# A graph layer on one core: larger column transfers, six degree buffers, and PSUM banks dealt out anew

### What is the reference?

```python
# x: 8192 x 128, adj: 8192 x 8192, weight: 128 x 128, all float32
degree = jnp.sum(adj, axis=1)
d_is = degree ** (-0.5)
normalized_adj = d_is[:, None] * adj * d_is[None, :]
support = x @ weight
out = normalized_adj @ support
x = _layernorm(x + out, axis=-1)      # eps 1e-5
```

### What was edited?

The number of buffers for degree pieces goes from 4 to 6 (each 128 x 1024 float32), and seven blocks rather than six of row 0 are loaded in column form for its degree. A block is loaded by one DMA of 1 MB in place of two of 512 KB. Six output rows rather than four are resident; the banks of `support` and `deg_ps` are gone, and both use the two rotating banks in turn with the folds. The order of the rows in a stage is altered so that three resident rows come last, and the others are spread. The splits go from 64 to 68, with other counts by stage, and twelve rather than ten half buffers hold the high parts. The loads of `x_t` and `x_n` and the stores stand in the list that the plan simulates; the times that the plan assumes are altered in places.

```diff
-NATURAL = 4
+NATURAL = 6
...
-EXTRA = 6
-RESIDENT = (3, 7, 11, 15)
+EXTRA = 7
+RESIDENT = (3, 7, 11, 13, 14, 15)
 ROTATING = 2
 RESULTS = 4
 XG = 4
 
 FIRST_SPLIT = 7
-SPLITS = {7: 4, 8: 5, 9: 5, 10: 7, 11: 8, 12: 9, 13: 12, 14: 12, 15: 2}
+SPLITS = {7: 4, 8: 6, 9: 8, 10: 7, 11: 8, 12: 8, 13: 12, 14: 11, 15: 4}
 SPLIT_AT = {k: [2 + 12 * n // count for n in range(count)] for k, count in SPLITS.items()}
-HALVES_FROM = [FIRST_SPLIT] * 4 + [12] * 4 + [11] * 2
+HALVES_FROM = [FIRST_SPLIT] * 4 + [12] * 6 + [11] * 2
...
-    return there + [i for i in ((k + 1 + m) % S for m in range(S)) if i not in there]
+    rest = [i for i in ((k + 1 + m) % S for m in range(S)) if i not in there]
+    if k == S - 1:
+        return there + rest
+    held = [i for i in rest if i in RESIDENT]
+    order = there + [i for i in rest if i not in RESIDENT]
+    for n, i in enumerate(held[:-1 - TAIL]):
+        order.insert(len(there) + 2 + 3 * n, i)
+    return order + held[-1 - TAIL:]
...
+    out = [("xt", 0)] + [("kept", 0, j) for j in kept(0)]
+    out += [("extra", 0, 1 + near(0) + n) for n in range(EXTRA)]
...
+        if k < LAST:
+            out.insert(out.index(("stream", k, S // 2)), ("xt", k + 1))
+    for g in range(XG):
+        out.insert(out.index(("stream", LAST - 1, S - TAIL - XG + g)), ("x", g))
+    for p in range(S):
+        q = p + RING + 4
+        out.insert(out.index(("stream", LAST, q)) + 1 if q < S else len(out), ("store", p))
...
+BANK_USES = [("support", 0), ("parts", 0)]
+for step in range(S):
+    for at in range(S):
+        if not is_resident(step, at):
+            BANK_USES.append(("fold", step, at))
+        if at == PREPARE_AT and step < LAST:
+            BANK_USES += [("support", step + 1), ("parts", step + 1)]
+BANK_USE = {use: n for n, use in enumerate(BANK_USES)}
...
-                for h in range(H):
-                    sp.dma_start(stream[:, q % RING, h * H:h * H + H, :], block_t[:, h * H:h * H + H, :])\
-                        .then_inc(stream_loaded[q % RING], 16)
+                sp.dma_start(stream[:, q % RING, :, :], block_t).then_inc(stream_loaded[q % RING], 16)
...
-                for h in range(H):
-                    sp.dma_start(cache[:, at, h * H:h * H + H, :], adj_t[j, r, :, h * H:h * H + H, :])\
-                        .then_inc(kept_loaded[at], 16)
+                sp.dma_start(cache[:, at, :, :], adj_t[j, r]).then_inc(kept_loaded[at], 16)
...
+            def wait_bank(*use):
+
+                if BANK_USE[use] < ROTATING:
+                    return
+                what, *before = BANK_USES[BANK_USE[use] - ROTATING]
+                if what == "fold":
+                    pe.wait_ge(chunk_folded, FOLD_AT[tuple(before)] + 1)
+                if what == "support":
+                    pe.wait_ge(scaled_ready, B * (before[0] + 1))
+                if what == "parts":
+                    pe.wait_ge(degree_ready, before[0] + 1)
```

More of the change, by code:

```diff
@@ L53, in rows_of @@
     there = [i for i in range(k, -1, -1) if k - i <= near(i)]
-    return there + [i for i in ((k + 1 + m) % S for m in range(S)) if i not in there]
+    rest = [i for i in ((k + 1 + m) % S for m in range(S)) if i not in there]
[6 more added lines that the diff above has]
+    return order + held[-1 - TAIL:]
 ROWS = [rows_of(k) for k in range(S)]
 CACHED = [sum(i <= k <= i + near(i) for i in range(S)) for k in range(S)]
-LAST = S - 1
 def is_split(k, pos):
@@ L92, in load_order @@
 def load_order():
-    out = [("kept", 0, j) for j in kept(0)] + [("extra", 0, 1 + near(0) + n) for n in range(EXTRA)]
+    out = [("xt", 0)] + [("kept", 0, j) for j in kept(0)]
+    out += [("extra", 0, 1 + near(0) + n) for n in range(EXTRA)]
     for k in range(S):
@@ L102, in load_order @@
         out += streams[-TAIL:]
+        if k < LAST:
[5 more added lines that the diff above has]
+        out.insert(out.index(("stream", LAST, q)) + 1 if q < S else len(out), ("store", p))
     return out
+LAST = S - 1
 LOADS = load_order()
-RINGED = [load for load in LOADS if load[0] != "kept"]
+RINGED = [load for load in LOADS if load[0] in ("stream", "extra")]
 RING_AT = {load: q for q, load in enumerate(RINGED)}
@@ L125 @@
 KEPT_AT, KEPT_LAST = kept_places()
+IDLE = [s for s in range(KEPT_SLOTS) if KEPT_LAST[s][1] < LAST]
+IDLE_AFTER = max((("kept", *KEPT_LAST[s]) for s in IDLE), key=lambda load: (load[2], ROWS[load[2]].index(load[1])))
 def half_places():
@@ L141 @@
 HALF_AT = half_places()
-HALF_FREED = [("parts", 7)] * 4 + [("degree", 12)] * 4 + [("parts", 11)] * 2
+HALF_FREED = [("parts", 7)] * 4 + [("degree", 12)] * 6 + [("parts", 11)] * 2
 FOLDS = [(k, pos) for k in range(S) for pos in range(S) if not is_resident(k, pos)]
 FOLD_AT = {fold: n for n, fold in enumerate(FOLDS)}
+BANK_USES = [("support", 0), ("parts", 0)]
[6 more added lines that the diff above has]
+BANK_USE = {use: n for n, use in enumerate(BANK_USES)}
 COPIES = [pos for pos in range(S) if is_resident(LAST, pos)]
@@ L159, in plan @@
     highs, lows = [], []
-    for n, load in enumerate(LOADS):
+    for load in LOADS:
+        if load[0] == "xt":
+            task(load, "SP", 0.25, [("support", load[1] - 1)] if load[1] else [])
+        if load[0] == "x":
+            task(load, "SP", 1.0, [("free", *IDLE_AFTER)])
+        if load[0] == "store":
+            task(load, "SP", 0.25, [("norm", load[1])])
+        if len(load) < 3:
+            continue
         kind, a, b = load
@@ L188, in plan, with bank_free @@
              16.0 * (r - 1) + 11.0 * n / len(FAR[r]), 0.1)
+    def bank_free(*use):
+        if BANK_USE[use] < ROTATING:
+            return []
+        before = BANK_USES[BANK_USE[use] - ROTATING]
+        return [{"support": ("scale", before[1]), "parts": ("degree", before[1])}.get(before[0], before)]
     def prepare(r):
-        pe.append(task(("support", r), "PE", 1.0))
-        pe.append(task(("parts", r), "PE", 0.95, row_sums[r]))
+        pe.append(task(("support", r), "PE", 1.0, [("xt", r)] + bank_free("support", r)))
+        pe.append(task(("parts", r), "PE", 0.95, row_sums[r] + bank_free("parts", r)))
         task(("degree", r), "DVE", 0.35, [("parts", r)] + [("far", z) for z in
              range(FAR_BEFORE[r], FAR_BEFORE[r + 1])], -1000.0 + r)
-        task(("power", r), "POOL", 1.0, [("degree", r)])
+        task(("power", r), "POOL", 1.5, [("degree", r)])
         task(("scale", r), "ACT", 1.9 if r in SPLIT_AT else 1.3, [("power", r), ("support", r)],
@@ L200, in turn @@
         done = ("copy", p) if is_resident(LAST, p) else ("fold", LAST, p)
-        pe.append(task(("turn", p), "PE", 0.62, [done] + ([("ln", p - 2)] if p >= 2 else [])))
+        pe.append(task(("turn", p), "PE", 0.5, [done] + ([("ln", p - 2)] if p >= 2 else [])))
     prepare(0)
@@ L206, in plan @@
             load = ("stream", k, pos) if pos >= CACHED[k] else ("kept", ROWS[k][pos], k)
-            n = FOLD_AT.get((k, pos), -1)
-            begin = [load, ("scale", k)] + ([("fold", *FOLDS[n - ROTATING])] if n >= ROTATING else [])
+            begin = [load, ("scale", k)]
+            if not is_resident(k, pos):
+                begin += bank_free("fold", k, pos)
             at = 16.0 * k + pos
@@ L238, in plan @@
                     turn(pos - 1)
-                task(("ln", pos), "DVE", 2.7, [("turn", pos)] + ([("norm", pos - 2)] if pos >= 2 else []),
-                     at + 2.5)
+                task(("ln", pos), "DVE", 2.5, [("turn", pos), ("x", pos // B)] +
+                     ([("norm", pos - 2)] if pos >= 2 else []), at + 2.5)
+                stored = [("store", pos - RESULTS)] if pos >= RESULTS else []
                 task(("root", pos), "POOL", 1.0, [("ln", pos)])
                 task(("shift", pos), "DVE", 0.2, [("root", pos)], at + 2.6)
-                task(("norm", pos), "ACT", 1.7, [("shift", pos)], at + 3)
+                task(("norm", pos), "ACT", 1.7, [("shift", pos)] + stored, at + 3)
             if pos == PREPARE_AT and k < LAST:
@@ L282, in plan @@
             queue = sent["SP"] if (turn_of % 2 or not sent["FAR"]) and sent["SP"] else sent["FAR"]
-            packet = 0.0625 / H if queue is sent["SP"] else 0.0625 * FAR_W / 4
+            packet = 0.0625 if queue is sent["SP"] else 0.0625 * FAR_W / 4
             queue[0][1] -= packet
@@ L379, in gnn_layernorm, with support, deg_ps @@
         y = row_acc_new[:, 2:4, :].rearrange("p a (b f) -> p a b f", b=B)
[L382 to L385, removed]
+        result = cache[:, IDLE[XG], :, :].rearrange("p a (b f) -> p a b f", b=B)
         def x_res(p):
-            return cache[:, idle[p // B], p % B, :].rearrange("p (b f) -> p b f", b=B)
+            return cache[:, IDLE[p // B], p % B, :].rearrange("p (b f) -> p b f", b=B)
         prod = psum("prod", [P, ROTATING, C])
         resident = psum("resident", [P, len(RESIDENT), C])
-        support = psum("support", [P, B, F])
-        deg_ps = psum("deg_ps", [P, B, F])
+        def support(r):
```

(56 more changed lines are left out.)

### Where does the old version spend its time?

How to read it: one execution, slowest core, us unless ns; L and a number is a source line. 1 busy time by engine, 2 the same in 40 slices (tenths; PEclk the granted TensorE clock), 3 DMA queues, 4 the chain that set the end, 5 groups by cost and what they waited for, 6 DMA issues and landing times.

```text
span 1026.3 us, 9125 instructions
## 1 busy us (share of the span) xinstructions
PE 900.6 (88%) x2624; PEld 476.0 (46%) x2624; DVE 745.0 (73%) x1097; ACT 367.9 (36%) x638; POOL 47.0 (5%) x40
## 2 busy tenths in 40 slices
PE   0087796796997999899999999999999999999795
PEld 0043342342442444344455555546566657776452
DVE  2555675776876768577798798787797989884576
ACT  3334244243142332404043332423241554642244
POOL 0000000000000000000000000000000000000122
PEclk9998898999999999899999999999999999999898
DMA  9999999999999999999999999998989798969492
GB/s 353 408 408 408 408 409 408 408 407 408 408 409 408 393 408 408 408 397 391 402 362 407 372 383 330 408 328 289 388 308 368 239 373 300 353 220 414 149 322 82
DMA packets 107329, 370.83 MB, mean 361 GB/s; under 512 B 11920, under 2 KB 12048, under 8 KB 106768
## 3 DMA queue, kind: packets, MB, share of 16 engines
q1 hardware_dynamic: 80784, 287.41, 73.4%
q10 hardware_dynamic: 26496, 82.85, 20.6%
HBM read 366.02 MB, written 4.19 MB: 361 GB/s over the span
## 4 chain that ended last, share of the span: by engine, by line
PE 53%; DMA 12%; DVE 4%; issue 2%; ACT 1%; SPq 0%; POOL 0%; DVEq 0%; ACTq 0%
PE prod L678 28%; DMA stream<-adj_t 10%; PE resident L678 8%; PE prod L692 4%; PE prod L694 3%; PE prod L696 3%; DMA cache<-adj_t 3%; PE resident L692 1%; PE resident L694 1%; PE resident L696 1%; PE support L649 1%; PE deg_ps L656 1%; DVE pair_sum L757 1%; DVE out_acc L786 1%; DVE stream_lo L804 0%
## 5 line engine op out<-in xcount | busy, mean ns | idle before, releaser
L678 PE MATMUL prod<-stream,scaled 128*128 128x512 f32 x920 | 422.8, 608 | 39.4 <-DMA stream<-adj_t 34.0
L575 ACT ACTIVATE natural<-natural 128x1024 f32<-128x1024 f32 (+1 forms) x184 | 172.0, 936 | 365.3 <-DMA natural<-adj_n 217.0
L678 PEld LDWEIGHTS prod<-stream,scaled 128*128 128x128 f32 x920 | 175.9, 195 | 255.7 <-issue 237.7
L757 DVE TENSOR_TENSOR pair_sum<-stream 128x1024 f32<-128x1024 f32 x126 | 153.8, 1221 | 83.4 <-DMA stream<-adj_t 81.6
L602 ACT ACTIVATE hi<-stream 128x1024 fp32r<-128x1024 f32 x104 | 106.0, 1052 | 161.2 <-DMA stream<-adj_t 119.7
L786 DVE TENSOR_TENSOR out_acc<-prod,out_acc 128x512 f32<-128x512 f32 x168 | 114.8, 685 | 61.5 <-PE prod L678 52.0
L678 PE MATMUL resident<-stream,scaled 128*128 128x512 f32 x304 | 139.5, 600 | 9.0 <-DMA stream<-adj_t 9.0
L804 DVE TENSOR_TENSOR stream_lo<-stream,hi 128x1024 fp32r<-128x1024 f32 x104 | 124.0, 1217 | 24.2 <-ACT hi L602 24.2
L765 DVE TENSOR_TENSOR quad_sum<-pair_sum 128x512 f32<-128x512 f32 x161 | 111.4, 692 | 16.9 <-DVE row_acc_old L737 0.5
L678 PE MATMUL prod<-cache,scaled 128*128 128x512 f32 x240 | 107.9, 600 | 4.1 <-ACT scaled L587 4.1
L757 DVE TENSOR_TENSOR pair_sum<-cache 128x1024 f32<-128x1024 f32 x51 | 62.2, 1219 | 45.2 <-DMA cache<-adj_t 45.0
(11 more groups left out here) (56 smaller groups left out, 573.6 us busy)
## 6 DMA issues: line engine op xcount, KB each, us to landing
stream<-adj_t SPq DMA_DIRECT2D x422, 512.0 KB, 9.0
natural<-adj_n ACTq DMA_DIRECT2D x132, 512.0 KB, 7.6
cache<-adj_t SPq DMA_DIRECT2D x102, 512.0 KB, 10.8
natural<-adj_n ACTq DMA_DIRECT2D x52, 256.0 KB, 6.4
xt<-x_t SPq DMA_DIRECT2D x16, 256.0 KB, 7.3
cache<-x_n SPq DMA_DIRECT2D x4, 1024.0 KB, 11.9
out<-cache SPq DMA_DIRECT2D x16, 256.0 KB, 4.4
w_sb<-weight SPq DMA_DIRECT2D x1, 64.0 KB, 3.3
```

The costliest lines, as they stand in the source:

```text
L575: nc.scalar.activation(piece, piece, ACT.Copy, accum_out=far_parts[:, b, n // B:n // B + 1])\
L678: ins = nc.tensor.matmul(target, scaled[:, k % 2, b, :], chunk[:, b, :], start=begin and b == 0, stop=end and b == B - 1)
L757: nc.vector.tensor_tensor(pair_sum[:, :, :], chunk[:, 0:2, :], chunk[:, 2:4, :], ALU.add).then_inc(pair_done, 1)
```

### What were the times without the change?

| | |
|---|---|
| median of three executions | 1031.16 us (1030.52 to 1033.71) |
| the profiled execution | 1028.25 us, its span 1026.3 us |
| TensorE busy | 900.6 us, 88% of the span |
| VectorE busy | 745.0 us, 73% |
| ScalarE busy | 367.9 us, 36% |
| moved by DMA | 370.83 MB, 361 GB/s over the span |

### What did the forecast say?

Transfers were taken to bound the kernel up to about 480 us, and PE's own work late in the run. The sum was 1031.2 - 3 (rate) - 2 (start) - 2.6 (splits) - 3 (late waits), about 1021 us, range 1008 to 1034.

### Faster or slower?

Run time went down by 2.7%.

The kernel takes 1003.25 us (1002.81 to 1003.50) against 1030.84 us of the kernel before in the same comparison: a ratio of 0.973, 95% interval 0.9706 to 0.9755. That is 27.6 us less, and outside the range of the prediction.

The account below looks back on a forecast made before the run.

Parts of the forecast that it names:

- What bounds the kernel: Whole run: transfers bound it up to about 480 us, at 402 to 408 GB/s; late, only PE's own work counts.
- The rate of the transfers: Early, up to about 480 us: 1 MB transfers with fewer, longer packets gain 3 us, a guess between nothing and 6.
- Six buffers let the degree pieces catch up: Early: degree pieces, left behind by the column queue's larger share, catch up when the column ring is full; no separate size.
- The way to the other side: End of each of the first seven stages: late degree pieces make PE wait about 2 us, ending at 1035 us; slower 0.18.
- The start: Row 0: one block fewer in the degree pieces makes its start an estimated 2 us earlier.
- Four more splits: Late: four more chunks split, at 2.79 us each against 3.43 plain, gain 4 x 0.64 = 2.6 us.
- fewer late waits: Late: less queueing of splits and folds behind each other may return 3 us of PE's waits.
- The folds were called off the path: DVE: two more rows in PSUM remove 32 folds of 0.685 us, 22 us of DVE, which is off the path.
- Support and degrees in the rotating banks cost nothing: Rotating banks: support and degrees there cost nothing, since the blocks behind them are resident and need no bank.

### Why the prediction missed the size

The main cause of the outcome is the length of the packets in which the column blocks are moved, 8 KB rather than 4 KB, together with six buffers for the degree pieces: it is worth 15.0 of the 27.6 us. The changed kernel with 4 KB packets and a plan made for them took 1018.25 us, with 8 KB packets 1003.25. The second cause is the idle time at the start of the last stage, about 7 us, which the changed kernel no longer has.

The direction was right, the size was not: about 10 us were forecast. Step by step:

- **What bounds the kernel.** That transfers bound it up to about 480 us held for the most part: the rate rose, and the seventh degree came 10.1 us sooner. It is a looser bound than the forecast had it, which read TensorE as busy 49 to 53 us of 60: from 360 to 420 and from 420 to 480 us it was 58.2 and 56.5 before, and in the changed kernel it is 57 to 60 from 240 us on. That only TensorE's own work counts later held up to the last stage, not in it (below).
- **The rate of the transfers, put down at 3 us.** This is the step that failed most. The argument was that the queue of the degree pieces, q10, with more packets for a megabyte than that of the column blocks, q1, took less time for it (40.8 against 41.9 us, summed over the 16 DMA engines), so longer packets promise little. But there were hardly any 8 KB packets to compare: of the 107329 packets of the kernel before, 106768 were under 8 KB. In the changed kernel a megabyte on q1 takes 40.2 us of the engines where it was 41.9, the rate from 60 to 480 us rises from 406 to 415 GB/s, and the time from the first degree to the seventh falls from 404.8 to 395.0 us. 1 MB transfers of 4 KB packets left it at 404.8 us with the plan of the changed kernel and 402.1 with a plan of their own, so the packets do it, not the number of transfers. Of the 15.0 us, the traces place 7.1 us in that stretch (402.1 to 395.0) and 1.7 us ahead of it; the remaining 6 are behind it, where single traces scatter too much to name a cause.
- **Six buffers let the degree pieces catch up.** Right, and much more weighty than it was taken to be: with four buffers in the changed kernel the time is 1024.24 us, and the 1 MB transfers added alone to the kernel before bring no gain at all (1034.62 us). In both, the pieces run behind and the rate falls, to 350 and 345 GB/s from 180 to 240 us; with six it is 411 there.
- **The way to the other side: late degrees, 2 us in each of seven stages.** The mechanism came, in the first stages: TensorE waited 37.0 us for scaled support up to 300 us, and the third degree was 8.4 us later than before. The price did not come: the transfers stayed full, the columns loaded meanwhile were used in the next stage, and the fourth degree was 4.8 us earlier than before. That wait cost nothing in the end, since the transfers were the limit and stayed busy with work that was needed soon. With four buffers they did not stay full, and there this way to the other side is what came: the 1 MB transfers alone ended at 1034.62 us, TensorE having waited 74.0 us for scaled support.
- **The start, put down at 2 us earlier.** It came 0.3 us earlier.
- **Four more splits, 2.6 us, and fewer late waits, 3 us, in the late stages.** Two split chunks still take 5.57 us, so the price of a split held. From the seventh degree to the last the kernel is 5.5 us faster, but two traces of the same instructions (the kernel before, and the same with one instruction of its last stage moved) differ by 8.1 us there. TensorE's waits for other engines from 480 us to the last degree add up to 4.8 us in the changed kernel, and to 7.6 and 12.8 in those two. So the sum is neither shown nor contradicted.
- **The folds were called off the path.** That failed in the last stage. There a fold, the addition of a finished chunk by VectorE, stood in VectorE's order behind the low half of a split block that landed late; VectorE waited 11.97 us and TensorE 6.0. The forecast read TensorE's busy share of a late window, 59.9 of 60 us from 780 to 840 us, and not that from 900 to 960 us, where it was 54.2. Moving that single low half behind two folds in the kernel before took it from 1030.41 to 1023.35 us. In the changed kernel the last stage takes 77.2 us rather than 86.5. The first three chunks there go to resident rows now, which need no fold: with the plan made without the loads of `x_t` and `x_n` and the stores, VectorE waited 4.91 us again at a low half and the stage still took 76.9 us. So the resident rows, not the plan's knowledge, are what the runs point to; a run with the old set of resident rows was not made, so this is not shown.
- **Support and degrees in the rotating banks cost nothing.** TensorE waited 0.7 us in all at the degree products for a bank, and no wait for a fold is over 1.5 us, so this held.

What stays open: why the 8 KB packets ran faster, and what of the 15.0 us is their rate and what the larger share of their queue, since no run parts the two; what the number of transfers costs by itself (512 KB halves and 1 MB transfers, both of 4 KB packets and in the same order, took 1034.02 and 1025.56 us); and where the 6.8 us are that the kernel lost with the plan made without the small loads and the stores.

### What carries over to other kernels?

Where transfers bound a stage, look for the length of their packets and for which queue gets which share, and price both on rows that hold the new length; here two queues at the old length said nothing on it. A change of the share can need buffers in the queue that loses, and an order planned for the new pace: here the long packets alone gained nothing (1034.62 us), with four buffers the changed kernel took 21 us more than with six, and a plan made for its packets was worth 7.3 us to the kernel with 4 KB packets (1025.56 to 1018.25). Where an engine works through a fixed order, look at what stands behind each instruction that waits for a late transfer; a short one moved was worth 7 us.

### What did the runs show of the hardware?

- With column packets of 8 KB the transfers ran at 411 to 417 GB/s in windows of 60 us between 60 and 480 us, in the kernel before with 4 KB at 399 to 408, both with full DMA share.
- Two full queues took turns packet by packet: 1339 and 1338 packets in 35 us, with 9.79 and 4.82 MB.
- Transfers of 512 KB to 64 partitions each, with packets of 8 KB, ran at 252 GB/s beside the degree pieces; 512 KB over 128 partitions with packets of 4 KB ran at 408.
